# A metaformer block: the routed weights of the shared basis, made once as rows and spread by transfers

### Which function is being tuned?

```python
probs = softmax(xt @ w_router)
topk_p, topk_idx = top_k(probs, 4)
topk_w = topk_p / (sum(topk_p) + EPS)
gate = (xt @ w_gate).reshape(T, K, I)
up = (xt @ w_up).reshape(T, K, I)
basis = silu(gate) * up
mix = p / (sum(p) + EPS)                 # [E, K], from the amplitudes
mixed = einsum('tek,tki->tei', mix[topk_idx], basis)
down = einsum('tei,ih->teh', mixed, w_down)
out = einsum('teh,te->th', down, topk_w * expert_scale[topk_idx]) + shared
```

### What does the change do?

In pass 0, two row matmuls a chunk make the weights of all eight indices as rows [8, 392], one for the chunk itself and one for the chunk four later. ScalarE copies them out of bank 5 and stores them to `coef_d` in device memory. From pass 1 on, a transfer issued by ScalarE reads one row of one index and chunk, and writes it to all 128 partitions of `coef`, which has four slots in the place of `cst`; VectorE multiplies by that. Pass 0 keeps the weight matmul to bank 4, and is written out in place of a loop, and so is the step between passes 0 and 1. The copy of the mix column to `mixk` goes.

```diff
-    mixk = small("mixk", [ES, 2, 1], F32R)
+    coef = at("coef", oW + 28224, [P, HCH, TC], F32)
+    rows = at("rows", oW + 43904, [K, TC], F32)
+    coef_d = nc.dram_tensor("coef_d", [K * TOK], F32, kind="Internal").ap()
-    KSPLIT = 3
+    KSPLIT = 2
     def passes(eng, run, last_run):
-        with eng.Fori(0, K // 2) as kk:
+        for p in range(2):
+            run(p, p, 0, p, None)
+        with eng.Fori(1, K // 2) as kk:
...
     # TensorE, chunk
-                if f == 0:
-                    pe.wait_ge(acc_ready, m + IT)
-                    pe.wait_ge(y_ready, NCH + 1)
-                    mm = nc.tensor.matmul(banks[4][:, 0:TC], mixcol(par), cst[:, ds(c * TC + half * HALF, TC)], start=True, stop=True)
+                if isinstance(p, int) and p == 0:
+                    row_chunk = c + f * HC
+                    pe.wait_ge(cst_ready, row_chunk + 1)
+                    if c == 0 and f == 0:
+                        pe.wait_ge(y_ready, NCH + 1)
+                    pe.wait_ge(rows_kept, c * IT + f)
+                    rm = nc.tensor.matmul(banks[5][0:K, 0:TC], smr[:], cst[:, row_chunk * TC:(row_chunk + 1) * TC],
+                                          start=True, stop=True)
+                    rm.then_inc(coef_rows, 1)
+                    if f == 0:
+                        pe.wait_ge(acc_ready, m + IT)
+                        mm = nc.tensor.matmul(banks[4][:, 0:TC], view(smr, 0, [0, P], parts=ES), cst[:, c * TC:(c + 1) * TC],
+                                              start=True, stop=True)
                 mm.then_inc(gu_ready, 1)
...
     # ScalarE
+        def keep_row(c, f):
+            act.wait_ge(coef_rows, c * IT + f + 1)
+            if c or f:
+                act.wait_ge(rows_stored_c, (c * IT + f) * 16)
+            nc.scalar.activation(rows[:], banks[5][0:K, 0:TC], ACT.Copy).then_inc(rows_kept, 1)
+            act.wait_ge(rows_kept, c * IT + f + 1)
+            act.dma_start(bass.AP(coef_d.tensor, (f * K * HC + c) * TC, [[HC * TC, K], [1, TC]]), rows[:]
+                          ).then_inc(rows_stored_c, 16)
+        def load_coef(n, c):
+            act.dma_start(coef[:, c, :], bass.AP(coef_d.tensor, n * TC, [[0, P], [1, TC]])).then_inc(coef_loaded, 16)
+        def run(p, last):
+            for c in range(HC):
+                n = p * HC + c
+                silu(n, 0)
+                if c < HC - 1 or not last:
+                    act.wait_ge(coef_loaded, n * 16 - 16 * (HC - 1))
+                    act.wait_ge(k_scaled, (n - (HC - 2)) * IT)
+                    load_coef(n + 1, (c + 1) % HC)
+                silu(n, 1)
+        for c in range(HC):
+            for f in range(IT):
+                silu(c, f)
+                keep_row(c, f)
+        act.wait_ge(gu_ready, PC)
+        act.wait_ge(rows_stored_c, PC * 16)
+        load_coef(HC, 0)
+        with act.Fori(1, 2 * K - 1) as p:
+            run(p, False)
+        run(2 * K - 1, True)
...
     # VectorE, split_basis and chunk
-        nc.vector.tensor_copy(mixk[:, par, :], smr[:, ds(k, 1)]).then_inc(k_split, 1)
-                nc.vector.tensor_tensor(prod[:, f, :], prod[:, f, :], banks[4][:, 0:TC], ALU.mult).then_inc(k_scaled, 1)
+                if isinstance(p, int) and p == 0:
+                    weight = banks[4][:, 0:TC]
+                else:
+                    if f == 0:
+                        dve.wait_ge(coef_loaded, (p * HC + c) * 16 - 16 * (HC - 1))
+                    weight = coef[:, ds(c, 1), :]
+                nc.vector.tensor_tensor(prod[:, f, :], prod[:, f, :], weight, ALU.mult).then_inc(k_scaled, 1)
```

More of the change, by code:

```diff
@@ L209, in metaformer_kernel @@
     prod = at("prod", oW + 40768, [P, 2, TC], F32)
+    coef = at("coef", oW + 28224, [P, HCH, TC], F32)
+    rows = at("rows", oW + 43904, [K, TC], F32)
+    assert oW + 43904 + 4 * TC <= oG
     wdh = at("wdh", oG + 32768, [P, IT, C], F32R)
@@ L1977, in leave @@
                            fin[c % NFIN][:, ct, :].rearrange("p (b t) -> p b t", t=HW)).then_inc(stored[c % NFIN], 16)
+    coef_rows, rows_kept, rows_stored_c, coef_loaded = (
+        sem("coef_rows"), sem("rows_kept"), sem("rows_stored_c"), sem("coef_loaded"))
     def passes(eng, run, last_run):
-        with eng.Fori(0, K // 2) as kk:
+        for p in range(2):
+            run(p, p, 0, p, None)
+        with eng.Fori(1, K // 2) as kk:
             for par in range(2):
@@ L1987, in passes @@
         last_run(2 * K - 1, 1)
-    def mixcol(par):
-        return view(mixk, par, [0, P], parts=ES)
     OUT_BANKS = 3
@@ L2024, in run @@
         def run(p, k, half, par, out_chunk):
+            if isinstance(p, int) and p == 0:
+                for c in range(HC):
+                    chunk(p, half, par, c)
+                return
             with pe.Fori(0, HC) as c:
@@ L2038, in basis_scalar, with silu @@
     def basis_scalar(act):
[L2039 to L2045, removed]
+        def silu(n, f):
+            m = n * IT + f
+            act.wait_ge(gu_ready, m + 1)
+            act.wait_ge(acc_ready, m + 1)
+            nc.scalar.activation(sgk[:, f, :], banks[f][:, 0:TC], ACT.Silu).then_inc(k_silu, 1)
+        def keep_row(c, f):
[17 more added lines that the diff above has]
+                silu(n, 1)
+        for c in range(HC):
+            for f in range(IT):
[7 more added lines that the diff above has]
+        run(2 * K - 1, True)
     def split_basis(dve, p, k, par):
@@ L2050, in split_basis @@
         nc.vector.tensor_copy(kwh[par][:], kraw[:]).then_inc(k_split, 1)
-        nc.vector.tensor_copy(mixk[:, par, :], smr[:, ds(k, 1)]).then_inc(k_split, 1)
-        dve.wait_ge(k_split, p * KSPLIT + 2)
+        dve.wait_ge(k_split, p * KSPLIT + 1)
         nc.vector.tensor_tensor(kwl[par][:], kraw[:], kwh[par][:].bitcast(F32), ALU.subtract).then_inc(k_split, 1)
```

### What did one profiled run look like?

The page is one execution under the profiler, slowest core; times in us unless marked ns, Lnnn a source line. Parts: engine busy times, 40 slices in busy tenths (PEclk is TensorE's granted clock), DMA queues, the critical chain, the costliest instruction groups (busy, mean ns, idle before and its releaser), DMA issues.

```text
span 1690.7 us, 24913 instructions
## 1 busy us (share of the span) xinstructions
PE 1564.4 (93%) x8954; PEld 1497.9 (89%) x8954; DVE 1156.9 (68%) x1681; ACT 509.8 (30%) x779; POOL 250.9 (15%) x171
## 2 busy tenths in 40 slices
PE   3867868999999999799699999999999999999996
PEld 3655657899999999799699999999999999999996
DVE  5899897877787786688689997454444555544453
ACT  2434433234334333577443343111111111001100
POOL 4432431122222221000231220100000000000000
PEclk9967869999999999799799999999999999999998
DMA  7545211000000000110000101210000014453226
GB/s 175 134 103 133 87 37 47 1 1 0 0 0 0 0 5 21 44 31 0 1 20 20 39 19 45 76 42 33 25 25 25 25 63 63 68 51 56 101 19 58
DMA packets 110791, 71.60 MB, mean 42 GB/s; under 512 B 74212, under 2 KB 102806, under 8 KB 110486
## 3 DMA queue, kind: packets, MB, share of 16 engines
q1 hardware_dynamic: 105943, 70.87, 18.6%
q10 hardware_dynamic: 4800, 0.09, 0.2%
HBM read 56.70 MB, written 16.19 MB: 43 GB/s over the span
## 4 chain that ended last, share of the span: by engine, by line
PE 79%; DVE 11%; issue 5%; ACT 2%; POOL 1%; DMA 1%; ACTq 0%; SPq 0%; DVEq 0%; POOLq 0%
PE bank L1664 43%; PE bank L1280 9%; PE bank L1292 9%; PE bank L1475 8%; PE bank L1755 4%; PE bank L276 1%; DVE S L344 1%; PE bank L830 1%; DVE SQ L336 1%; DVE HL L1354 1%; DVE amax L611 1%; PE bank L310 1%; PE bank L2019 1%; PE bank L1700 1%; DVE gate L1135 1%
## 5 line engine op out<-in xcount | busy, mean ns | idle before, releaser
L1664 PE MATMUL bank<-xhi,kwh 128*128 (+1 forms) x1024 | 349.9, 342 | 0.3 <-DVEq L2119 0.3
L1664 PE MATMUL bank<-xlo,kwh 128*128 (+1 forms) x1024 | 349.3, 341 | 0.0
L1664 PE MATMUL bank<-xhi,kwl 128*128 (+1 forms) x1024 | 349.0, 341 | 0.0
L2062 DVE TENSOR_TENSOR prod<-sgk,bank 128x392 f32<-128x392 f32 x128 | 72.0, 562 | 271.5 <-ACT sgk L2045 271.5
L2045 ACT ACTIVATE sgk<-bank 128x392 f32<-128x392 f32 x128 | 63.9, 500 | 530.5 <-PE bank L2019 274.4
L1664 PEld LDWEIGHTS bank<-xhi,kwh 128*128 128x128 f32 x1024 | 192.6, 188 | 0.7 <-issue 0.7
L1664 PEld LDWEIGHTS bank<-xlo,kwh 128*128 128x128 f32 x1024 | 192.4, 188 | 0.0
L1664 PEld LDWEIGHTS bank<-xhi,kwl 128*128 128x128 f32 x1024 | 192.2, 188 | 0.0
L1292 PE MATMUL bank<-HH,wq 128*128 128x392 f32 x512 | 183.6, 359 | 1.5 <-DVE HL L1354 1.5
L1292 PE MATMUL bank<-HL,wq 128*128 128x392 f32 x512 | 173.4, 339 | 0.0
L1280 PE MATMUL bank<-XH,wq 128*128 128x392 f32 x512 | 171.5, 343 | 1.6 <-DVE XH L1084 0.9
(11 more groups left out here) (220 smaller groups left out, 3115.6 us busy)
## 6 DMA issues: line engine op xcount, KB each, us to landing
cwraw<-in_L_conv_conv_w SPq DMA_DIRECT2D x16, 576.0 KB, 3.7
kraw<-in_L_ffn_w_gate SPq DMA_DIRECT2D x16, 512.0 KB, 3.4
kraw<-in_L_ffn_w_up SPq DMA_DIRECT2D x16, 512.0 KB, 4.9
y_d<-XC SPq DMA_DIRECT2D x8, 784.0 KB, 3.9
fin<-y_d SPq DMA_DIRECT2D x8, 784.0 KB, 9.7
out<-fin SPq DMA_DIRECT2D x32, 196.0 KB, 7.8
X<-in_x SPq DMA_DIRECT2D x12, 392.0 KB, 5.9
raw<-in_L_ffn_up_kernel SPq DMA_DIRECT2D x8, 512.0 KB, 5.3
```

What stands on the lines that cost most here:

```text
L1664: mm = nc.tensor.matmul(dst, w(t), v(t), start=t == 0 and k == 0, stop=t == n - 1 and k == 2)
L2062: nc.vector.tensor_tensor(prod[:, f, :], sgk[:, f, :], banks[2 + f][:, 0:TC], ALU.mult).then_inc(k_prod, 1)
```

### How long did it take before?

| | before |
|---|---|
| median of 3 runs | 1688.12 us (1683.82 to 1688.9) |
| profiled execution | 1692.55 us |
| its span | 1690.7 us |
| mean granted TensorE clock | 0.953 |
| TensorE matmul busy | 1564.4 us (93%) |
| VectorE busy | 1156.9 us (68%) |
| ScalarE busy | 509.8 us (30%) |

### Did it help?

Faster: a run takes 0.67% less time than it did.

| | before | after |
|---|---|---|
| median | 1688.30 us (7 runs, 1683.82 to 1694.22) | 1678.06 us (7 runs, 1675.41 to 1681.07) |
| ratio | | 0.9933, 95% interval 0.9919 to 0.9946 |
| profiled execution | 1692.55 us | 1679.34 us |
| its span | 1690.7 us | 1677.5 us |

The change makes the kernel 10.2 us faster by the medians, which is 0.6%; by the ratio it is 0.7%.

A forecast was written before the change was run, and what follows sets the result against it. The prediction took TensorE to bound the shared-basis stage: from 1688.1 us, 52 fewer matmuls at 0.179 us take off 9.3 us and the first transfer adds about 1 us, giving 1680 us, range 1673 to 1687.

The forecast's parts named there:

- the price of a matmul: Shared-basis stage: each matmul costs 100 / 559 = 0.179 us, not its row's 342 ns; net 52 fewer save 9.3 us.
- rows and transfers stay hidden: Shared-basis stage: VectorE, ScalarE and 200 KB weight transfers issued about a chunk (8.6 us) ahead add nothing beyond the first transfer.
- the written-out pass is free: Pass 0: straight-line code should cost nothing, as the unrolled last pass keeps TensorE at 60 of 60 us.
- late transfers: Passes 8 to 14: output stores delay transfers to 9.7 us; 28 chunks wait 1.1 us, about 1710 us; slower: chance 0.09.
- one microsecond for the first transfer: Before pass 1: the first weight transfer waits for the last row's store, adding about 1 us.
- what 0.179 us is: Shared-basis stage: the 0.179 us a matmul costs was called close to its weight load of 188 ns.

### Why was the prediction right, and where it was off?

**The main cause.** The kernel became faster because, net, 52 matmuls left a TensorE stream that has no gaps: the weight matmul of 60 chunks went (a chunk is 392 tokens of one pass, with 48 gate and up matmuls), and eight row matmuls came. In the profiles the stage of the shared basis went from 591.1 to 581.9 us, 9.2 us less; 52 matmuls at 0.178 us are 9.3 us. With one weight matmul a chunk put back into the changed kernel and all else kept, the stage took 592.6 us, and the kernel 1688.62 us, the time of before (ratio 0.9997, 95% interval 0.9987 to 1.0006).

**Right: the price of a matmul.** The prediction did not take the 342 ns that the weight matmul's row gives as its duration, but divided a full window by its count, 100 us / 559 = 0.179 us. Measured with 60 and with 180 matmuls added to the changed kernel, one costs 10.7 / 60 = 0.178 us and 32.0 / 180 = 0.178 us. At 342 ns the gain would have been 17.8 us, nearly twice what came.

**Right: rows and transfers stay hidden.** The prediction priced the work of ScalarE and VectorE and the weight transfers at nothing, but for the first transfer. With the rows, their stores and all 60 transfers taken out, so that every pass multiplies by the weights of index 0, the stage took 580.4 us, only 1.5 us less than with them, and eight row matmuls at 0.18 us are 1.4 us of that. Transfers are issued a chunk (8.6 us) ahead and land in 3.0 us at the median. The Trainium skill has this as a rule, to issue a transfer early and wait for its semaphore late ("DMA: Bandwidth & Descriptors", section "Rules for kernel authors"); this trace agrees: from 1060 us on TensorE's matmuls wait 4.2 us in all, none of it put down to a transfer.

**Right: the written-out pass is free.** The prediction took it that pass 0 as straight-line code keeps TensorE full. In the kernel after, the chain of waits goes from 1075.59 us through pass 0 into pass 1 as matmuls without a break.

**Did not happen: late transfers.** The prediction's strongest case for a slower kernel, about 1710 us, was that in passes 8 to 14 output stores delay every weight transfer to 9.7 us, past the 8.6 us of a chunk, and that TensorE then waits for each. Four of the 60 transfers did land only after 8.4 to 10.1 us. Each was issued 6.0 us after the first of four output stores, with the fetch of the next basis weights in between; which of the two delays them is not shown. No other took more than 6.7 us. And the four cost TensorE nothing: VectorE waited at most 0.9 us at a time and ScalarE once 3.8 us. With one matmul a chunk put back ScalarE waited 11.4 us in three waits, and TensorE for none.

**Wrong: one microsecond for the first transfer.** The prediction's sum was 9.3 us less for the matmuls, and 1 us more because the first transfer waits for the store of the last row before pass 1. That 1 us is the term that failed. The transfer was issued at 1114.64 us, 2.2 us into pass 1, and TensorE waited for nothing there; the chain of waits, read up to 1640 us, runs from 1112.43 us through 527.72 us of matmuls without a break. Without that term the sum from 1688.1 us was 1678.8 us; 1678.06 us came. The microsecond between 9.2 us in the stage and 10.2 us in the medians is no part of the cause: the time outside the stage varies by 5.5 us between the six profiles.

**Half right: what 0.179 us is.** The prediction set it beside the weight load's 188 ns. That the two numbers are close is not the cause. A row matmul loads only 8 weight columns, in 0.09 us, while the matmul before it runs; that matmul still holds its place for 0.18 us, from 1111.91 to 1112.09 us in the timeline of the kernel after (start us, us, engine, line, operation):

```profile
1111.91 0.34 PE L1668 MATMUL bank<-xhi,kwl 128*128 128x392 f32 x1
1111.92 0.09 PEld L2028 LDWEIGHTS bank<-cst,smr 96*8 96x8 f32 x1
1112.09 0.34 PE L2028 MATMUL bank<-cst,smr 96*8 96x392 f32 x1
1112.09 0.19 PEld L1668 LDWEIGHTS bank<-xhi,kwh 128*128 128x128 f32 x1
1112.27 0.34 PE L1668 MATMUL bank<-xhi,kwh 128*128 x1
```

And a load of 128 columns need not take 0.18 us: with three extra matmuls a chunk of 98 moving columns in place of 392, and the same weight loads, these loads started 0.11 us apart, and one matmul cost 0.112 us instead of 0.178. So at 392 columns the columns set the price, and the weight load of the next matmul is hidden behind them.

The Trainium skill gives the gap of an isolated matmul at full clock as N / 2.4 + 2.5 ns ("TensorE: Matmul & The Clock Gate", section "Back-to-back issue gap"), an estimate of 166 ns for 392 columns. The same section of the Trainium skill says that with many columns this is longer than the spacing in a stream of weight loads and matmuls. In the stream here it is shorter: the 0.178 us is 7% above it, and the measurement decides.

### What carries over to other kernels?

In a stream that keeps TensorE full, price a matmul by the spacing of starts, from the chain of waits or from a window and its count; its duration in a row overlaps its neighbours and was here 1.9 times too long (342 ns against 179). A matmul that only spread a row over the partitions cost here as much as any other of 392 columns, 0.18 us, and a transfer did the same for nothing, issued a chunk (8.6 us) ahead and landing in 3.0 us at the median. When a change should be worth half a per cent, time the stage by the first and last start of one row: here that settled tenths of a microsecond, while the rest of the kernel moved by 5.5 us between profiles.

### What did the runs show of the hardware?

A matmul with a weight load of 128 columns behind it cost the longer of two times here: that of its own columns, or 0.11 us for the load. At 392 columns it cost 0.178 us, and a load of only 8 columns behind it did not shorten that. At 98 columns it cost 0.112 us, and at 224 columns, in an earlier stage of the kernel before, 0.114 us (1044 matmuls in 119.03 us, granted clock 0.98): there the next weight load sets the pace, with one start every 0.11 us. So a quarter of the columns saved only 37% of the price (0.112 against 0.178 us). The duration of a weight load is no price either: the loads of the short matmuls show 190 ns in their row.
